# Slot logits of a soft mixture in eight one-bank steps instead of four two-bank steps, a bias split moved and divided on GpSimd, and new orders of all engines

## The diff under test

The logits step covers one bank (128 x 512): eight steps a block instead of four, step st with h = st // 4, k = st // 2 % 2 and bank c = st % 2. A step waits for the exponential of the step two before it, so two steps can be under way, each with its own transposed maxima. VectorE still normalises 128 x 1024 at a time. The combine maxima are kept in four parts and reduced in one instruction. On GpSimd the bias split PH becomes PHA, PHB and PHC, and the first four RA and RG entries stand ahead of it. The orders of all engines are new; the lists are cut here, the lists of stage A for PE, ACT and DVE and of stage D are changed in small exchanges of neighbours. The arena grows by 256 words a partition.

```diff
     "POOL": """
-    PH.0 RA0.0 PH.1 PX.0 RG0.0 PH.2 PH.3 W.0 WA.0 RA0.1 W.1 WA.1 W.2 WA.2 W.3 WA.3 RG0.1 W.4 WA.4 W.5 WA.5 W.6
-    RA1.0 WA.6 RA0.2 W.7 WA.7 RG1.0 RG0.2 RA1.1 RA0.3 RG1.1 RG0.3 RA0.4 RA1.2 RG1.2 RG0.4 RA1.3 RA0.5 RG1.3
-    RG0.5 RA0.6 RA1.4 RG0.6 RG1.4 RA1.5 RA0.7 RG1.5 RG0.7 RA1.6 RG1.6 RA1.7 RG1.7""",
+    RA0.0 RG0.0 RA0.1 RG0.1 PHA.0 PHB.0 PHC.0 PHA.1 PHB.1 RA0.2 PHC.1 RA1.0 PHA.2 PHB.2 PHC.2 PHA.3 PHB.3 RG1.0
+    PHC.3 W.0 RG0.2 WA.0 PX.0 W.1 RA1.1 WA.1 W.2 WA.2 RA0.3 RG1.1 W.3 WA.3 W.4 WA.4 W.5 WA.5 W.6 RG0.3 WA.6 W.7
+    WA.7 RA0.4 RA1.2 RG0.4 RG1.2 RA1.3 RA0.5 RG1.3 RG0.5 RA0.6 RA1.4 RG1.4 RG0.6 RA1.5 RA0.7 RG1.5 RG0.7 RA1.6
+    RG1.6 RA1.7 RG1.7""",
...
@@ ORDER_BD, PE (two lines of it) @@
-    LG1.0 SG4.1 SU3.1 SG5.1 MT1.0 SU4.1 SH1.0 Z.3 LG2.0 SU5.1 XT0.0 MT2.0 XT1.0 SH2.0 UC.1 LG3.0 UT.1 SG0.2 ZT.3
+    BC1.3 LG2.0 SU2.1 SG3.1 Z.3 LG3.0 MT2.0 SG4.1 SH2.0 SU3.1 SG5.1 MT3.0 SU4.1 SH3.0 LG4.0 ZT.3 SU5.1 MT4.0
...
@@ ORDER_BD, ACT (the lines with the third block's SG steps) @@
-    MT1.1 SH1.1 ZT.4 UC.2 UT.2 SG0.3 MT2.1 SG1.3 SH2.1 SG2.3 SG3.3 SG4.3 MT3.1 SG5.3 SH3.1 MC.1 ZT.5 MT0.2 SH0.2
+    SH5.1 SG0.3 UT.2 MT6.1 SH6.1 ZT.4 MT7.1 SG1.3 MC.1 SH7.1 MT0.2 SG2.3 SH0.2 SG3.3 MT1.2 SH1.2 SG4.3 MT2.2
+    SG5.3 SH2.2 MT3.2 SH3.2 MT4.2 SH4.2 UC.3 MT5.2 SH5.2 MT6.2 UT.3 SG0.4 SH6.2 SG1.4 MT7.2 ZT.5 SG2.4 MC.2
...
@@ -538,11 +551,12 @@
         phib = xacc[0:3, :, :].rearrange("p s d -> p (s d)")
         phib_t = wb3[0:3, :, :].rearrange("p b d -> p (b d)")
         phib_h = w3y[0:3].rearrange("p b d -> p (b d)")[:, 0:HALF // 2].bitcast(BF16)
-        nmd = tb([P, 32])
-        nmd3 = tb([P, P], BF16)
-        mdT = tb([64, P], BF16)
+        nmd = tb([P, 16])
+        nmd3 = [tb([P, P], BF16) for _ in range(2)]
+        mdT = [tb([64, P], BF16) for _ in range(2)]
         dsum = tb([P, 32])
-        nmc = tb([P, K, 2, 32])
+        nmc = tb([P, K, 4, 32])
+        mcn = tb([P, K, 32])
         mc3 = tb([P, K, P], BF16)
         den = tb([P, K, 16])
         route = tb([P, K, NB, 16])
@@ -966,35 +980,32 @@
                     for k in range(K):
                         last = tr(low[:, 3, k * P:(k + 1) * P], uR[:, b, k * P:(k + 1) * P], ident)
                     last.then_inc(s.uC_T, 1)
-                for st_ in range(4):
-                    h, k = st_ // 2, st_ % 2
+                for st_ in range(8):
+                    h, k, c = st_ // 4, st_ // 2 % 2, st_ % 2
                     if n == f"LG{st_}":
-                        if st_ == 0:
+                        if st_ < 2:
                             pe.wait_ge(s.uC_ready, at(b))
                             if b == 0:
                                 pe.wait_ge(s.phib_ready, 1)
                             else:
-                                pe.wait_ge(s.eD_ready, at(b - 1, 4, 3))
+                                pe.wait_ge(s.eD_ready, at(b - 1, 8, 6 + c))
                         else:
-                            pe.wait_ge(s.eD_ready, at(b, 4, st_ - 1))
-                        for c in range(2):
-                            o = high[:, c, :]
-                            col = h * HALF + c * 512
-                            mm(o, uR[:, b, k * P:(k + 1) * P], phiC[:, col:col + 512], start=True, stop=False)
-                            last = mm(o, con("ones3"), phib3[:, col:col + 512], start=False, stop=True)
-                        last.then_inc(s.lg_mm, 1)
+                            pe.wait_ge(s.eD_ready, at(b, 8, st_ - 2))
+                        col = h * HALF + c * 512
+                        mm(high[:, c, :], uR[:, b, k * P:(k + 1) * P], phiC[:, col:col + 512], start=True, stop=False)
+                        mm(high[:, c, :], con("ones3"), phib3[:, col:col + 512], start=False, stop=True).then_inc(s.lg_mm, 1)
                     if n == f"MT{st_}":
-                        pe.wait_ge(s.md_ready, at(b, 4, st_))
-                        if st_ == 0 and b > 0:
+                        pe.wait_ge(s.md_ready, at(b, 8, st_))
+                        if st_ > 0:
+                            pe.wait_ge(s.mdT_ready, at(b, 8, st_ - 1))
+                        elif b > 0:
                             pe.wait_ge(s.mcT_ready, at(b - 1))
-                        tr(high[:, 3, 0:64].bitcast(BF16), nmd3, identb[:, :]).then_inc(s.md_T, 1)
+                        tr(high[:, 3, P + 64 * c:P + 64 * (c + 1)].bitcast(BF16), nmd3[c], identb[:, :]).then_inc(s.md_T, 1)
                     if n == f"SH{st_}":
-                        pe.wait_ge(s.mdT_ready, at(b, 4, st_))
-                        pe.wait_ge(s.lg_read, at(b, 4, st_))
-                        for c in range(2):
-                            last = mm(high[:, c, :], mdT, selD[:, c * 512:(c + 1) * 512],
-                                      start=False, stop=True, skip_group_check=True)
-                        last.then_inc(s.lg_shift, 1)
+                        pe.wait_ge(s.mdT_ready, at(b, 8, st_))
+                        pe.wait_ge(s.lg_read, at(b, 8, st_))
+                        mm(high[:, c, :], mdT[c], selD[:, 0:512], start=False, stop=True,
+                           skip_group_check=True).then_inc(s.lg_shift, 1)
                 for q in range(4):
                     if n == f"XT{q}":
                         h = q // 2
@@ -1352,16 +1363,16 @@
                     if b >= 2:
                         act.wait_ge(s.xt_mm, at(b - 2, 4, 3))
                     av(uT[u].rearrange("p k d -> p (k d)"), low[:, 3, 0:T], ACT.Copy).then_inc(s.uT_ready, 1)
-                for st_ in range(4):
-                    h, k = st_ // 2, st_ % 2
+                for st_ in range(8):
+                    h, k, c = st_ // 4, st_ // 2 % 2, st_ % 2
                     if n == f"MT{st_}":
-                        act.wait_ge(s.md_T, at(b, 4, st_))
-                        av(mdT, high[0:64, 3, 0:64].bitcast(BF16), ACT.Copy).then_inc(s.mdT_ready, 1)
+                        act.wait_ge(s.md_T, at(b, 8, st_))
+                        av(mdT[c], high[0:64, 3, P + 64 * c:P + 64 * (c + 1)].bitcast(BF16), ACT.Copy).then_inc(s.mdT_ready, 1)
                     if n == f"SH{st_}":
-                        act.wait_ge(s.lg_shift, at(b, 4, st_))
-                        if k == 0 and b > 0:
+                        act.wait_ge(s.lg_shift, at(b, 8, st_))
+                        if k == 0 and c == 0 and b > 0:
                             act.wait_ge(s.xt_mm, at(b - 1, 4, 2 * h + 1))
-                        av(eD[h][:, k, :], high[:, 0:2, :].rearrange("p c t -> p (c t)"), ACT.Exp).then_inc(s.eD_ready, 1)
+                        av(eD[h][:, k, c * 512:(c + 1) * 512], high[:, c, :], ACT.Exp).then_inc(s.eD_ready, 1)
                 if n == "MC":
                     act.wait_ge(s.mc_T, at(b))
                     av(mcR[0:64, b, :], high[0:64, 3, 0:P].bitcast(BF16), ACT.Copy).then_inc(s.mcT_ready, 1)
@@ -1755,23 +1766,25 @@
                         h = H3[u][:, 2 * q:2 * q + 2, :].rearrange("p j t -> p (j t)")
                         w = 1.0 if m == 2 else wsel[:, b, m:m + 1]
                         V.scalar_tensor_tensor(h, low[:, 3, :], w, h, ALU.mult, ALU.mult).then_inc(s.sk_hid, 1)
-                for st_ in range(4):
-                    h, k = st_ // 2, st_ % 2
-                    lg = high[:, 0:2, :].rearrange("p c (n q) -> p (c n) q", q=PSLOT)
+                for st_ in range(8):
+                    h, k, c = st_ // 4, st_ // 2 % 2, st_ % 2
+                    lg = high[:, c, :].rearrange("p (n q) -> p n q", q=PSLOT)
                     if n == f"LG{st_}":
                         dr()
-                        dve.wait_ge(s.lg_mm, at(b, 4, st_))
+                        dve.wait_ge(s.lg_mm, at(b, 8, st_))
                         if b == 0:
                             dve.wait_ge(s.phib_ready, 1)
                         V.tensor_reduce(nmd, lg, X, ALU.max, negate=True)
                         dr()
-                        V.tensor_copy(nmd3[:, 0:32], nmd)
-                        dr()
-                        V.tensor_tensor(nmd3[:, 32:64], nmd, nmd3[:, 0:32], ALU.subtract).then_inc(s.md_ready, 1)
-                        V.tensor_reduce(nmc[:, k, h, :], lg.rearrange("p n q -> p q n"), X, ALU.max,
+                        V.tensor_copy(nmd3[c][:, 0:16], nmd)
+                        dr()
+                        V.tensor_tensor(nmd3[c][:, 32:48], nmd, nmd3[c][:, 0:16], ALU.subtract).then_inc(s.md_ready, 1)
+                        V.tensor_reduce(nmc[:, k, 2 * h + c, :], lg.rearrange("p n q -> p q n"), X, ALU.max,
                                         negate=True).then_inc(s.lg_read, 1)
+                for st_ in range(4):
+                    h, k = st_ // 2, st_ % 2
                     if n == f"SH{st_}":
-                        dve.wait_ge(s.eD_ready, at(b, 4, st_))
+                        dve.wait_ge(s.eD_ready, at(b, 8, 2 * st_ + 1))
                         ev = eD[h][:, k, :].rearrange("p (n q) -> p n q", q=PSLOT)
                         V.reduce_sum(dsum, ev, X)
```

(96 more changed lines are left out.)

133 lines of the change are left out of this document (40 added, 93 removed).

## The computation

```python
def _L2_ffn_ref(x, phi_w, phi_b, expert_w, expert_b):
    t, z, d = x.shape                                   # 8, 256, 128
    logits = (jnp.einsum('tzd,ed->tze', x, phi_w) + phi_b).reshape(t, z, n, p)   # n 64, p 32
    D = jax.nn.softmax(logits, axis=3)
    C = jax.nn.softmax(logits, axis=2)
    X_tilde = jnp.einsum('tznp,tzd->npd', D, x)
    X_tilde = jnp.clip(X_tilde, -33000.0, 65000.0)
    ...
    Y_tilde = jnp.einsum('npd,ndH->npH', X_tilde, expert_w) + expert_b[:, None, :]
    Y = jnp.einsum('tznp,npH->tzH', C, Y_tilde)
    return Y

# first layer
n1 = _layernorm(x, ln1_w, ln1_b)
rw = _gating(n1.reshape(b * t, c), smha_sim, smha_gates, MIN_ATT).reshape(b, t, -1)
q = jnp.einsum('btc,ech,bte->bth', n1, q_proj, rw)
```

## Baseline

| | before |
|---|---|
| time, median of 3 runs | 1338.59 us (1337.62 to 1344.19) |
| the profiled execution's own time | 1348.07 us |
| its span | 1346.3 us |
| PE / PEld / DVE / ACT / POOL busy | 1107.3 / 784.2 / 749.8 / 448.1 / 176.7 us |
| 0 to 60 us (start of stage A) | PE busy 11.07, POOL 26.00, clock 0.68 |
| 60 to 120 us | PE busy 40.74, POOL 44.22, clock 0.75 |
| 200 to 300 us (stage A) | PE busy 97.20, clock 0.98 |
| 620 to 680 us (stage B) | PE busy 55.85, DVE 37.24, ACT 22.70, clock 1.00 |
| 740 to 800 us (end of stage B) | PE busy 47.53, DVE 43.95, ACT 12.24, clock 0.83 |
| 800 to 832 us | PE busy 20.84, DVE 19.81, ACT 5.17, clock 0.76 |

### One profiled run, no edit

How to read it: one execution, slowest core, us unless ns; L and a number is a source line. 1 busy time by engine, 2 the same in 40 slices (tenths; PEclk the granted TensorE clock), 3 DMA queues, 4 the chain that set the end, 5 groups by cost and what they waited for, 6 DMA issues and landing times.

```text
span 1346.3 us, 17637 instructions
## 1 busy us (share of the span) xinstructions
PE 1107.3 (82%) x6726; PEld 784.2 (58%) x6726; DVE 749.8 (56%) x1645; ACT 448.1 (33%) x712; POOL 176.7 (13%) x170
## 2 busy tenths in 40 slices
...
DMA packets 12890, 35.21 MB, mean 26 GB/s; under 512 B 3552, under 2 KB 7296, under 8 KB 12035
## 3 DMA queue, kind: packets, MB, share of 16 engines
...
## 4 chain that ended last, share of the span: by engine, by line
PE 56%; issue 16%; DVE 13%; POOLq 4%; DVEq 4%; ACT 3%; POOL 2%; SPq 1%; DMA 1%; ACTq 0%
PE ps L1079 5%; PE ps L983 4%; PE ps L1009 4%; PE ps L1213 3%; PE ps L961 3%; PE ps L798 3%; PE ps L954 3%; PE ps L946 3%; PE ps L1067 3%; PE ps L808 2%; PE ps L1140 2%; DVE arena L1867 2%; PE ps L1156 2%; PE ps L844 2%; PE ps L832 1%
## 5 line engine op out<-in xcount | busy, mean ns | idle before, releaser
L1867 DVE TENSOR_REDUCE arena<-ps 128x8 f32<-128x2048 f32 x32 | 73.2, 2288 | 31.9 <-PE ps L1120 31.7
L1418 ACT ACTIVATE arena<-ps 128x2048 f32<-128x2048 f32 x32 | 60.1, 1879 | 84.0 <-PE ps L1144 84.0
L983 PE MATMUL ps<-arena,uR 128*128 128x512 f32 x128 | 76.8, 684 | 4.7 <-ACT arena L1364 4.7
L1009 PE MATMUL ps<-arena 128*128 128x128 f32 x512 | 70.9, 296 | 11.8 <-DVE xacc L1789 8.1
L1009 PEld LDWEIGHTS ps<-arena 128*128 128x128 f32 x512 | 66.1, 208 | 19.0 <-DVE xacc L1789 10.7
L1067 PE MATMUL ps<-uR,arena 128*128 128x256 f32 x256 | 74.5, 387 | 0.7 <-ACT arena L1391 0.7
L1079 PE MATMUL ps<-arena 128*128 128x256 f32 x256 | 63.5, 397 | 5.2 <-DVE arena L1848 3.7
L1213 PE MATMUL ps<-arena 128*128 128x512 f32 x128 | 62.4, 632 | 3.4 <-DVE yT L1934 2.0
L1391 ACT ACTIVATE arena<-ps 128x512 f32<-128x512 f32 x64 | 38.3, 598 | 75.5 <-PE ps L1068 66.5
L798 PE MATMUL ps<-arena 128*128 128x256 f32 x256 | 59.7, 392 | 2.6 <-DVE arena L1616 2.6
L954 PE MATMUL ps<-x2R,arena 128*128 128x256 f32 x192 | 54.0, 404 | 9.3 <-DVE arena L1757 9.1
...
## 6 DMA issues: line engine op xcount, KB each, us to landing
...
```

Of the source, the lines that this page charges most:

```text
L983: mm(o, uR[:, b, k * P:(k + 1) * P], phiC[:, col:col + 512], start=True, stop=False)
L1009: last = mm(high[:, 2, t * P:(t + 1) * P], eD[h][:, k, col:col + P], uT[u][:, k, :], start=k == 0, stop=k == 1)
L1418: av(pexp[:, t, gp].rearrange("p c h t -> p (c h t)"), scores[:, :, :].rearrange("p c t -> p (c t)"), ACT.Exp, scale=SCALE3).then_inc(s.sc ...
L1867: V.tensor_reduce(nm[:, k, :, 2 * gp:2 * gp + 2], scores[:, :, :].rearrange("p c (h t) -> p c h t", h=2), X, ALU.max, negate=True).then_in ...
```

## Timing with the edit

Faster: a run takes 4.4% less time than it did.

The kernel after takes 1282.66 us (median of 4 runs, 1277.7 to 1284.85) beside 1338.32 us before (4 runs, 1337.62 to 1344.19). The ratio is 0.9562, with a 95% interval of 0.9523 to 0.9602. The medians are 55.7 us apart, where 28.6 had been forecast.

The account below looks back on a forecast made before the run. The prediction took the start and the end of stage B as latency-bound and its middle as TensorE-bound. It summed 1338.6 - 24 - 12 + 7 to about 1310 us, range 1286 to 1334.

Parts of the forecast that it names:

- 24 us off at the start: Start of stage A: root entries ahead of the bias split remove 20 us of VectorE's wait and part of another 15 us.
- 12 us off at the end of stage B: End of stage B: two one-bank steps under way shorten the logit steps, 12 to 16 us, taken as 12.
- 7 us on in its middle: Middle of stage B, bound by TensorE: extra transposes, shifts and table loads cost 7 us net of idle time won back.
- over some nine steps: End of stage B: the shorter step time was applied to some nine steps, giving 12 to 16 us off.
- 8.5 us for each pair of one-bank steps: End of stage B: VectorE becomes the limit, near 8.5 us a step against 10.2 to 10.4 us for two-bank steps.
- two steps under way: End of stage B: with two one-bank steps overlapping, VectorE becomes the limit, near 8.5 us a step.
- close to 1 us: Middle of stage B: transposes and shifts with their gaps cost close to 1 us per extra step, 24 in the full part.
- a gap of 0.32 us ahead of each shift matmul: Middle of stage B, TensorE: each of 32 more shifts begins with a gap of about 0.32 us.
- the idle time won back: Middle of stage B: TensorE idle time regained, subtracted from the extra steps' cost; no separate size given.
- The strongest way to the other side: Stage B: table loads and TensorE switches cost 2 us for each of 32 extra steps, 64 us, giving 1371 us; slower: 0.07.
- is needed only in stage B: Stage A, GpSimd: work put off behind the first roots is needed only in stage B, its pieces lying between later roots.

## Review

### Why the prediction was right or wrong

The direction was right and the size was half. The prediction had 1310 us from three terms: 24 us off at the start, 12 us off at the end of stage B and 7 us on in its middle. 1282.7 was measured, just under its range of 1286 to 1334.

**The main cause** is the place of the logit steps in the lists. With the new lists of stages B and D alone, the old two-bank steps kept, the kernel takes 0.9762 of the time before, 32 us less. In the old lists 8 whole two-bank steps begin behind the last expert product, at 10.7 us each (maxima at 752.1 to 826.7 us of the trace, seven intervals). After the change 9 one-bank steps do, the work of 4.5, at 4.0 us each (729.6 to 761.3 us, eight intervals). When three of the two-bank steps are put back behind the last product in the new lists, and nothing else, 23.4 of the 32 us are lost again. By these figures, as an estimate, 3.5 steps fewer at 10.7 us are 37 of the 47.6 us that the end of stage B became shorter, and the shorter steps the rest.

**The end of stage B, forecast 12 us off, was 47.6 us off.** The failed step is "over some nine steps": it took the number of steps at the end from the kernel before and changed only their length. The forecast of 8.5 us for each pair of one-bank steps was near in number (7.9 measured), and VectorE is the busiest engine there as forecast (48.52 of 56 us). But it was to come from two steps under way, and two-bank steps in the new lists already come 8.7 us apart: most of the shorter step is the order of the lists too. (By its own figures nine steps at 8.5 us and not 10.2 to 10.4 are 15 to 17 us off, not 12 to 16; the trace of before has 10.0 to 11.9 us from one maximum to the next.) The count was to be read from the new lists: ahead of the last product (UC.7) the old TensorE list has LG3.5 as its last logit step, a step of block 5, and the new one LG6.6, the seventh of block 6's eight. The steps that left the end went into the middle, where TensorE had 21 us without work (275.6 us busy of 297, from 447 to 744 us).

**What the one-bank steps do by themselves** was taken for the cause of the gain at the end. Each old list entry split into two halves side by side makes the kernel 1.62% slower: its end stays at 103.6 us, with the two halves together in the lists, their maxima 1.9 us apart and 10.9 us from one pair to the next. In the new lists the one-bank steps are worth a further factor of 0.9905: the middle is 12.7 us shorter than with two banks (319.8 against 332.5 us) and the end 4.6. So the second bank is what lets the earlier places be had at no loss in the middle. Its size is the least certain one: the factor is 12.7 us of timed executions, from two ratios whose intervals touch.

**The middle, forecast 7 us on, did not change by more than traces of one stage B differ.** It took 320.5 us after the change, and 324.6, 320.0 and 319.3 us in three traces of kernels with the old stage B, although it took in 3.5 double steps more. The price of the extra entries is real: with one-bank steps in the old lists the middle is 15.0 to 20.3 us longer for 32 more steps, 0.5 to 0.6 us a step where the prediction put in close to 1 us. Part of that 1 us was a gap of 0.32 us ahead of each shift matmul, read from the row of its weight load at 625.39 us. The gap is of the weight load alone; TensorE was still at the matmul ahead of it until 625.46 us:

```profile
625.19 0.27 PE L1068 MATMUL ps<-mcR,selPx 67*128 67x256 bf16 x1
```

And the new lists earn the price back, as TensorE is 287.0 us busy of 293 (435 to 728 us): the idle time won back is the term that was put too low.

**The strongest way to the other side did not come about.** It had the table loads and extra switches cost 2 us a step. The loads did double, from 32 to 64 in stage B at 1.28 us each, 41 us more of ScalarE, and TensorE did not wait longer for it: its waits for the gelu fell from 17.6 to 1.6 us, those for the exponential from 4.7 to 2.4 us. The Trainium skill, "ScalarE: Activation LUTs", section "What ACT_TABLE_LOAD costs", gives 1283 ns for the load, and the trace agrees with 1283 ns; it adds a drain of about 1380 ns to each switch, about 2.66 us in all. Here the measurement differs. In the trace of after an activation ends at 621.19 us, the load follows, and the next activation starts at 622.50 us, so that the whole switch takes 1.31 us:

```profile
620.59 0.60 ACT L1375 ACTIVATE arena<-ps 128x512 f32<-128x512 f32 x1 [0.97 <-PE ps L1007]
621.21 1.28 ACT L1356 ACT_TABLE_LOAD   x1
622.50 0.60 ACT L1356 ACTIVATE arena<-ps 128x512 f32<-128x512 f32 x1
```

ScalarE also had room for it: in the middle of stage B it is busy 159.8 of 293 us with all the loads.

**The start, forecast 24 us off, was 13.8 us off.** With all of stage A as after the change and the rest as before, the kernel takes 0.9897, 13.8 us less. The mechanism was right: the first q/k product begins at 43.7 us and not 63.2, and VectorE's waits for GpSimd's roots fall from 35.6 to 7.3 us. The failed step is that the waits were summed as if all lay on the path. TensorE has been busy 20.8 us longer by 120 us (72.65 against 51.81 us), 16.2 us longer by 200 us and 15.8 by 300. More of the lead is lost toward the end of stage A, and the first expert product of stage B begins 11.6 us earlier (between kernels with one and the same stage A that point moved by up to 7 us, so the timed 13.8 us is the better figure). That the work put off "is needed only in stage B" was true and not enough: with the four roots alone moved ahead and the rest in one piece behind them, VectorE waited 41.6 us for the next root, and the kernel was 1.08% slower.
